# Four graph layers on one core: layernorms, splits and layer ends taken block by block, degrees as columns

**Profiler page.** One profiled execution on the slowest core, in us unless ns is written; L12 is line 12 of the kernel. 1 busy time (PEld: TensorE's weight loads), 2 busy tenths in 40 slices (PEclk: granted clock), 3 DMA queues, 4 the chain that ended last, 5 costly groups with the idle time before them and its releaser, 6 DMA issues.

```text
span 3116.7 us, 50171 instructions
## 1 busy us (share of the span) xinstructions
PE 2156.7 (69%) x13338; PEld 1827.3 (59%) x13339; DVE 1636.8 (53%) x4074; ACT 533.3 (17%) x1534; POOL 1639.0 (53%) x1623
## 2 busy tenths in 40 slices
PE   1888869686766666676666653577777777767773
PEld 1333339486455665665655552577767777767773
DVE  7888662634553434334343344555555555555556
ACT  3666643322200000000000001111111111111101
POOL 0000000000277777777777763777777777777750
PEclk7888879888866666666666765555555555555555
DMA  3000000000722222222222213222222222322210
GB/s 57 0 0 0 0 1 0 1 0 4 208 60 58 60 58 58 61 58 61 58 58 61 58 43 92 72 71 70 82 72 70 70 70 71 83 71 71 60 39 21
DMA packets 184999, 164.07 MB, mean 53 GB/s; under 512 B 136910, under 2 KB 151099, under 8 KB 184955
## 3 DMA queue, kind: packets, MB, share of 16 engines
q0 software_dynamic: 51584, 107.40, 14.6%
q1 hardware_dynamic: 133371, 56.12, 7.2%
HBM read 146.00 MB, written 17.41 MB: 52 GB/s over the span
## 4 chain that ended last, share of the span: by engine, by line
POOL 37%; PE 20%; issue 17%; DVE 9%; PEld 7%; DMA 4%; ACT 2%; ACTq 1%; DVEq 1%; SPq 0%; POOLq 0%; PEldq 0%
POOL arena L553 21%; POOL arena L571 16%; PE ps L1510 7%; PEld ps L1451 7%; PE ps L1607 6%; DMA arena<-tab,idx_two 3%; DVE arena L748 2%; PE ps L1608 2%; PE ps L1488 1%; ACT arena L639 1%; PE ps L1407 1%; DVE arena L1142 1%; ACTq L633 1%; DVE arena L1233 1%; DVE st L777 1%
## 5 line engine op out<-in xcount | busy, mean ns | idle before, releaser
L553 POOL DMA_INDIRECT arena<-tab,idx_two x806 | 774.9, 961 | 1076.2 <-issue 1070.7
L571 POOL DMA_INDIRECT arena<-tab,idx_two x806 | 862.4, 1070 | 302.2 <-issue 294.3
L1407 PE MATMUL ps<-arena 128*128 128x128 f32 x3224 | 679.9, 384 | 347.0 <-DMA arena<-tab,idx_two 240.8
L1407 PEld LDWEIGHTS ps<-arena 128*128 128x128 f32 x3224 | 600.4, 282 | 426.7 <-issue 426.7
L1607 PE MATMUL ps<-arena 128*128 128x128 f32 x1660 | 640.0, 490 | 95.0 <-DVE ps L1252 47.7
L893 DVE TENSOR_SCALAR arena<-wide,rel 128x256 f32<-128x256 f32 x806 | 251.6, 386 | 558.9 <-PE ps L1407 558.7
L1607 PEld LDWEIGHTS ps<-arena 128*128 128x128 f32 x1660 | 445.9, 329 | 111.1 <-issue 108.6
L1608 PEld LDWEIGHTS ps<-arena 128*128 128x128 f32 x1660 | 453.9, 333 | 0.0
L1608 PE MATMUL ps<-arena 128*128 128x4 f32 x1660 | 355.1, 284 | 0.0
L1510 PE MATMUL ps<-arena 128*128 128x350 bf16 x806 | 266.1, 480 | 68.3 <-ACT arena L639 42.6
L1142 DVE TENSOR_SCALAR arena<-wide,rel 128x256 f32<-128x256 f32 x806 | 254.8, 353 | 2.8
(11 more groups left out here) (225 smaller groups left out, 1856.6 us busy)
## 6 DMA issues: line engine op xcount, KB each, us to landing
arena<-tab,idx_two POOLq DMA_INDIRECT x1612, 2.5
arena<-dst_lo_row SPq DMA_DIRECT2D x31, 832.0 KB
tab<-arena SPq DMA_DIRECT2D x26, 512.0 KB, 2.6
arena<-in_edge_attr_dram SPq DMA_DIRECT2D x30, 208.0 KB, 3.8
tab<-arena SPq DMA_DIRECT2D x1, 1716.0 KB, 10.7
arena<-in_dst_dram SPq DMA_DIRECT2D x4, 338.0 KB
out_dram<-X SPq DMA_DIRECT2D x1, 896.0 KB
out_dram<-X SPq DMA_DIRECT2D x1, 640.0 KB
```

The lines of the kernel that those rows point to most:

```text
L553: pool.indirect_dma_start(out=xg[:, k, :], out_offset=None, in_=tab2, in_offset=bass.IndirectOffsetOnAxis(ap=idx_two[:, s, k:k + 1], axis= ...
L571: pool.indirect_dma_start(out=xg3[s][:, k, :], out_offset=None, in_=tab3, in_offset=bass.IndirectOffsetOnAxis(ap=idx_two[:, s, k:k + 1], a ...
L1407: return pe.matmul(acc[:, bass.ds(b * P + w * P, P)], one, xg[:, k, :], start=False, stop=False, skip_group_check=True)
```

**Starting point.**

| what | before |
|---|---|
| time, median of 3 (lowest to highest) | 3121.07 us (3117.03 to 3124.63) |
| profiled execution, its time / its span | 3118.49 / 3116.7 us |
| TensorE busy | 2156.7 us (69%) |
| VectorE busy | 1636.8 us (53%) |
| ScalarE busy | 533.3 us (17%) |
| GpSimd busy | 1639.0 us (53%) |
| longest in the chain that ended last | gathers of the layers three and four, 21% and 16% of the span |

**Reference program.**

```python
h = jnp.maximum(_layernorm(x), 0.0)
x = x + L0(h)   # degree-normalised sums over neighbours of h @ W, + b; a * gelu(gate)
h = jnp.maximum(_layernorm(x), 0.0)
x = x + L1(h)   # h + 0.5 * mean over neighbours of h
h = jnp.maximum(_layernorm(x), 0.0)
x = x + L2(h)   # relu(h @ Wself.T + b + mean over edges of (h @ Wrel[type])[src])
h = jnp.maximum(_layernorm(x), 0.0)
x = x + L3(h)   # attention over edges, 4 heads: segment max, exp, weighted sums;
                # + bias + h, layernorm * gamma + beta, elu
```

**Change tried.** The degrees come out of TensorE as columns (the slab is the stationary operand, a column of ones is moved), where they were one row that was then turned. A layernorm takes its mean and variance from one statistics instruction per block, and is applied as scale and shift per block or per group of blocks; the relu is moved to where the result is next read. The split of the tables in three parts is done two blocks at a time among the slab casts. The layer ends (residual, table of the fourth layer, the last layernorm with its elu and output) run per block or per group, over the 25 blocks that hold data. ScalarE loads the base of each store singly, behind the store before.

```diff
+G2 = (slice(0, 4), slice(4, 14), slice(14, LIVE))
+G3 = (slice(0, 4), slice(4, 10), slice(10, 18), slice(18, LIVE))
+G4 = (slice(0, 9), slice(9, 18), slice(18, LIVE))
+TABLE3 = (slice(0, 8), slice(8, 16), slice(16, 22), slice(22, LIVE))
...
+            for b in TABLE3:
+                sp.wait_ge(s_ae, LIVE + (b.stop + 1) // 2)
+                sp.wait_ge(s_of, OF["att"] + 2 + b.stop // 2)
+                sp.dma_start(tab3.rearrange("(b p) d -> p b d", p=P)[:, b, :], T3[:, b, 0:ROW]).then_inc(s_tabr, 16)
...
+            def load_base(i, p):
+                return nc.values_load_multi_w_load_instructions(
+                    base_row[0:1, bass.ds(i * NP + p, 1)],
...
             def store_pairs(i):
+                base = load_base(i, 0)
                 for p in range(NP):
-                    if p % 4 == 0:
-                        bases = nc.values_load_multi_w_load_instructions(
-                            base_row[0:1, bass.ds(i * NP + p, min(4, NP - p))],
...
-                    act.activation(count[:, :, bass.ds(bases[p % 4], W)],
+                    act.activation(count[:, :, bass.ds(base, W)],
...
+                    if p + 1 < NP:
+                        base = load_base(i, p + 1)
...
+            def group_var(layer, source, g):
+                for b in range(g.start, g.stop):
+                    last = dve.bn_stats(bs[:, b, :], source[:, b, :])
+                step(last)
+                stats_var(layer, g)
...
+            def normalised(layer, k, g):
+                group_scale(layer, k, g)
+                for b in range(g.start, g.stop):
+                    dve.tensor_scalar(Hn[:, b, :], X[:, b, :], st[:, 5, b:b + 1], st[:, 1, b:b + 1], ALU.mult, ALU.add).then_inc(s_hn, 1)
...
-            layernorm("ln0", "c0", cen)
-            mark("h0")
+            group_var(0, X, G1[0])
...
-            step(dve.tensor_copy(deg_row, ps[0:1, 0:BW]))
-            mark("deg_row")
-            step(dve.tensor_reduce(total[:, :], deg_row, AX.X, ALU.add))
+            step(dve.tensor_copy(deg[:, :], small[:, 0:NB]))
+            step(dve.tensor_reduce(total[:, :], deg[:, :], AX.X, ALU.add))
...
+            def split_two(n, z, k):
...
+                for b in blocks:
+                    then(scaled(n, z, b))
...
+                then(dve.tensor_scalar(parts[:, 0, cols], rows, 0.0, None, ALU.max))
+                then(dve.scalar_tensor_tensor(rest, rows, 0.0, parts[:, 0, cols], ALU.max, ALU.subtract))
+                then(dve.tensor_copy(parts[:, 1, cols], rest))
+                then(dve.tensor_tensor(rest, rest, parts[:, 1, cols], ALU.subtract))
+                then(dve.tensor_copy(parts[:, 2, cols], rest))
+                dve.sem_inc(s_parts, len(blocks))
...
+                    split_two(n, z, 0)
+                    for b in range(HI):
+                        cast_slab(n + 1, b)
+                        if 2 * b + 2 < LIVE:
+                            split_two(n, z, b + 1)
...
-            layernorm("ln1", "c1", Hn)
...
+                if b > 0:
+                    dve.wait_ge(s_xb, b)
+                    dve.bn_stats(bs[:, b - 1, :], X[:, b - 1, :])
...
-            layernorm("ln2", "c2", Hn, "h2")
+            for k in range(2):
+                group_var(2, X, G2[k])
+                normalised(2, k, G2[k])
...
                 take_relations(b)
+                if b == 2:
+                    group_var(2, X, G2[2])
+                if b == 6:
+                    normalised(2, 2, G2[2])
...
+            for k in range(2):
+                prepare(k)
+                normalised(3, k, G3[k])
...
-            layernorm("ln4", "c4", cen)
+            attended(0)
+            attended(1)
+            affine(0)
+            attended(2)
+            affine(1)
+            finish(0)
+            affine(2)
+            finish(1)
+            finish(2)
...
-                    for c in range(0, SLAB[h], BK):
-                        n = min(BK, SLAB[h] - c)
-                        o = h * SLAB[0] + c
-                        last = pe.matmul(ps[0:1, o:o + n], ones_b[:, :], slab_sets[s][h][:, c:c + n], start=False, stop=False,
+                    for c in range(0, SLAB[h], P):
+                        o = (h * SLAB[0] + c) // P
+                        last = pe.matmul(small[:, o:o + 1], slab_sets[s][h][:, c:c + P], ones_b[:, :], start=False, stop=False,
```

More of the change, by code:

```diff
@@ L56 @@
 W_ALL = 16 * 13
-OF = {"gcn": 0, "rel": NB, "att": 2 * NB, "end": 3 * NB}
+LIVE = 25
+OF = {"gcn": 0, "rel": LIVE, "att": 2 * LIVE, "end": 3 * LIVE}
 PARTS = (slice(0, 14), slice(14, NB))
+G1 = (slice(0, LIVE),)
+G2 = (slice(0, 4), slice(4, 14), slice(14, LIVE))
+G3 = (slice(0, 4), slice(4, 10), slice(10, 18), slice(18, LIVE))
+G4 = (slice(0, 9), slice(9, 18), slice(18, LIVE))
+TABLE3 = (slice(0, 8), slice(8, 16), slice(16, 22), slice(22, LIVE))
 FULL = N // P
@@ L72 @@
 STAGES = 3
-LIVE = 25
 PAIRS = K // 2
@@ L113, in dram @@
             return nc.dram_tensor(name, shape, dt, kind="Internal").ap()
-        tab = [dram(f"tab{n}", (NPAD, D)) for n in (0, 1)]
-        tab2 = dram("tab2", (NPAD * R, D))
-        tab3 = dram("tab3", (NPAD, ROW))
+        tab = [dram(f"tab{n}", (LIVE * P, D)) for n in (0, 1)]
+        tab2 = dram("tab2", (LIVE * P * R, D))
+        tab3 = dram("tab3", (LIVE * P, ROW))
         tabs = [tab[0], tab[1], tab2, tab3]
@@ L366, in build @@
         ready = {m: sem("ready_" + m) for m in (
[3 rows of a table removed]
-            "score_tables bases counted deg_row parts0 parts1 final").split()}
+            "pads_set index_rows index_cols att weights c0_var ln0_std h0_scale deg sqrt_deg table0 agg0 "
+            "c1_var ln1_std h1_scale table1 x2 c2_var ln2_std h2_scale x3 c3_var ln3_std h3_scale "
+            "dst_pads links level2 x4 c4_var ln4_std h4_scale affine elu_exp "
+            "score_tables bases counted row_degrees final").split()}
         block = ctx.enter_context(nc.Block())
@@ L452, in _ @@
             t2 = tab2.rearrange("(b p r) d -> b p (r d)", p=P, r=R)
-            for b in range(NB):
+            for b in range(LIVE):
                 sp.wait_ge(s_of, OF["rel"] + b + 3)
@@ L500, in _ @@
             lo_rows(IT - 1, 0)
-            for n, b in enumerate(PARTS):
+            for n, b in enumerate(G4):
                 sp.wait_ge(ready["final"], n + 1)
@@ L586, in mark, with elu_exponent, group_std, normalise @@
                 act.sem_inc(ready[name], 1)
[L588 to L596, removed]
+            def elu_exponent(k):
+                g = G4[k]
+                act.wait_ge(ready["affine"], k + 1)
+                step(act.activation(below[:, g, :], cen[:, g, :], ACT.Relu, scale=-1.0))
+                step(act.activation(agg[:, g, :], below[:, g, :], ACT.Exp, scale=-1.0))
+                mark("elu_exp")
+            def group_std(layer, groups, k):
+                g = groups[k]
+                act.wait_ge(ready[f"c{layer}_var"], k + 1)
+                step(act.activation(st[:, 3, g], st[:, 2, g], ACT.Sqrt))
+                mark(f"ln{layer}_std")
+            def normalise(layer, groups, b, out, source, kind):
+                for k, g in enumerate(groups):
+                    if b == g.start:
+                        act.wait_ge(ready[f"h{layer}_scale"], k + 1)
+                act.activation(out[:, b, :], source[:, b, :], kind, bias=st[:, 1, b:b + 1], scale=st[:, 5, b:b + 1]).then_inc(s_hn, 1)
             def copy_turned(n, b, slots):
-                act.wait_ge(s_tp, NB * n + b + 1)
+                act.wait_ge(s_tp, LIVE * n + b + 1)
                 if b > 1:
-                    act.wait_ge(s_mo, NB * n + b - 1)
-                act.activation(lt[:, b % 2, :], slots[b % len(slots)], ACT.Copy).then_inc(s_lt, 1)
+                    act.wait_ge(s_mo, LIVE * n + b - 1)
+                act.activation(lt[:, b % 2, :], slots[b % len(slots)], ACT.Copy if n == 0 else ACT.Relu).then_inc(s_lt, 1)
             def cast_slabs(n):
@@ L657, in _ @@
                 copy_turned(0, b, turned0)
-            for b in range(NB):
-                if b + 2 < NB:
+            for b in range(LIVE):
+                if b + 2 < LIVE:
                     copy_turned(0, b + 2, turned0)
@@ L662, in _ @@
                 act.activation(gl[:, b % 2, :], gated[b % 2][:, D:2 * D], ACT.Gelu).then_inc(s_ae0, 1)
-            std("c1", "ln1")
+            group_std(1, G1, 0)
             with act.If(fits > 0):
-                act.wait_ge(ready["parts1"], 1)
                 cast_slabs(2)
-            std("c2", "ln2")
+            for k in range(2):
+                group_std(2, G2, k)
             for b in range(2):
                 copy_turned(1, b, turned1)
-            for b in range(NB):
-                if b + 2 < NB:
+            for b in range(LIVE):
+                if b == 4:
+                    group_std(2, G2, 2)
+                if b + 2 < LIVE:
                     copy_turned(1, b + 2, turned1)
-                act.wait_ge(s_mo, NB + b + 1)
+                act.wait_ge(s_mo, LIVE + b + 1)
```

(223 more changed lines are left out.)

71 lines of the change are left out of this document (40 added, 31 removed), and 3 rows, old and new, of the table ready.

**Forecast.** The kernel was taken as a line of stages on one core, each waiting for the one before; -36 -10 -28 +2 -27 +1 -4 -11 -16 -12 = -141 gave 2,980 us, between 2,950 and 3,015, faster 0.96.

**After the run.** The edit saved 4.5% of the run time.

The changed kernel takes 2979.65 us (2978.68 to 2980.62, four runs) against 3119.05 us before, a ratio of 0.9551 with a 95% interval of 0.9535 to 0.9568. Its profiled span is 2978.8 us, 137.9 us shorter than the 3116.7 us before.

A forecast was written before the change was run, and what follows sets the result against it.

The forecast's parts named there:

- The base loads: Pair-counting stage: single loads behind each store bring it from 316 us near its TensorE time, about 280 us: -36 us.
- The gap before the first sums: Between degrees and first sums: degrees as columns and splitting two blocks at a time shrink 38 us to about 10: -28.
- From the first sums to the second: End of first sums to second sums: -30 us, from terms of -27, +1 and -4.
- The two passes ahead of the layer: After the first sums: fewer passes over them give -4 us.
- The gap behind the layer: Between the first layer and the second sums: 35 us shrink to about 8: -27.
- the statistics inside the layer's block loop: Inside the first layer: the statistics give back 1 us.
- The degree matmuls: Degree stage: the matmuls themselves may cost 2 us more.
- From the third sums to the gathers: 53 us there lose about 16, since the layernorm overlaps the blocks and the table leaves in four parts.
- The fourth layer's edges: Gathers of the fourth layer, a long stage: not touched by the change, difference 0.
- The start and the relations: Start: first layernorm no longer delays the pair-counting stage, -10 us. Relations: 28 us ahead shrink to about 13, net -11.
- The end: Last stretch of the kernel: its 53 us lose about 12.

**Why the prediction was right, and where its terms were off.**

The time, 2980 us forecast and 2979.65 measured, came out right as a sum, and the largest terms, the stores and the two gaps before the sums, rested on the right mechanism. That it came within 1 us was luck: single terms erred by up to 5 us, one had the wrong sign and one step was left at nothing, and the errors cancelled.

**Main cause.** Most of the gain of 139 us is waiting between engines that went away, not work: TensorE's busy time went from 2156.7 to 2133.5 us, VectorE's from 1636.8 to 1620.0. Three parts were put back into the changed kernel one at a time. Base loads of four instead of single ones cost 43.6 us (3023.2 us), scaling and splitting the tables ahead of the sums instead of beneath them 45.4 us (3025.0 us), degrees as a row that is turned 12.4 us (2992.0 us). The second figure is an upper one, as that kernel put 23.1 us of VectorE work ahead of the first sums, where the old kernel had 17.9. The three were not put back together. What the layernorms and layer ends gave, the rest, is read from the traces alone.

**The base loads (forecast -36 us, measured -40).** Right, and shown. A load of four bases takes 0.907 us on ScalarE's queue, longer than the store of 0.48 us that it runs beneath; a load of one takes 0.28 us and fits. With three loads of four and one of one per chunk the stage took 313 to 316 us, with thirteen singles 273, of which TensorE is busy 266. The same singles in bunches of four made it 376 us. So neither the count nor the size of loads alone decides, but how much of them stands between two stores. The forecast reckoned 0.4 us lost for each of the 93 long loads; putting them back lengthened the stage by 42.7 us, 0.46 us each. The changed kernel's line of base loads (ns min/median/max) and its chain of waits show the single load beneath a store (start, duration, what):

```profile
L658 ACTq TENSOR_LOAD <-base_row x403: 271/276/494, 65.1 to 338.2; - x135
```

```profile
132.52 0.06 ACT arena L669
132.58 0.11 issue
132.69 0.28 ACTq L658
...
133.20 0.47 ACT arena L669
```

From one store to the next there are 0.68 us (132.52 to 133.20), against 1.24 us over a long load (127.66 to 128.90 in the kernel with long loads). By the 907 ns of a load of four and the 280 ns of a load of one each further base costs (907 - 280) / 3 = 209 ns. The Trainium skill (Runtime: NRT & Kernel Launch, section Instruction fetch mechanics) puts the runtime's own register loads at about 200 ns for each register; the loads of this kernel agree.

**The clock is a follower.** TensorE's granted clock in this stage was 0.99 after, 0.84 before, 0.81 with long loads and 0.76 with bunches, yet its busy time was 266, 266, 268 and 271 us. Only the loads differ between the changed kernel and those with long loads or bunches, and the lower clock added at most 5 us of busy time where the stage grew by 43 and 103 us. So the clock did not lengthen the stage by more than that; it was lower in the kernels in which TensorE waited longer.

**The gap before the first sums (forecast -28 us, measured -29.9).** Right. The degrees without a row and turns are 12.4 us of it. In the traces the scaling and splitting ahead of the sums shrank from 17.9 us to 2.7 us, another 15.2: the rest of it now runs beneath sums that TensorE bounds, 105.6 us long as before (105.8), with VectorE's work in them doubled from 24.7 to 52.8 us.

**From the first sums to the second (forecast -30 us, measured -28.2).** The sum was near, its terms were not. The two passes ahead of the layer became one and took 3.6 us instead of 7.3, as forecast (-4). The gap behind the layer shrank by 29.8 us, from 34.9 to 5.1, where 27 were forecast. But the statistics inside the layer's block loop, forecast at 1 us, are the mis-sized term: VectorE paces that loop, its four operations per block take 1.11 us from block to block where three took 0.86, and the loop went from 26.0 to 31.3 us, 5.3 longer.

**The degree matmuls (forecast +2 us, measured -2.9 with the clearing of PSUM before them).** This term was wrong in sign. With wide matmuls the chain of waits ran through TensorE for the first half of the stretch, and ScalarE waited 2.0 us for them; TensorE was busy all 38.5 us. With the narrow ones it is busy 23.0 of 35.6 us, and ScalarE's casts, busy 34.4 us, hold the stretch alone. The size is less sure than the sign: the kernels with degrees as columns took 35.6 to 37.1 us here, the two with a row 37.8 and 38.5.

**From the third sums to the gathers (forecast -16 us, measured -11.1).** This term was mis-sized. Four groups each pay for their own small statistics operations, about 1.9 us a group in the trace, so VectorE still works 35.0 of 41.6 us, and the last group's blocks and its part of the table (3.9 us from issue to landing) stand behind them all.

**The fourth layer's edges (forecast as before, measured +3.1 us).** A step left out. The first gather now begins while VectorE still runs the two passes moved there from the end of the layer. Of the changed kernel, VectorE's operations and GpSimd's first gather, then the first gather of the kernel before (start, duration, idle time before in brackets):

```profile
1776.82 3.49 DVE L1215 SCALAR_TENSOR_TENSOR Hn<-Hn,vecs 128x3200 f32<-128x3200 f32 x1
1780.35 1.83 DVE L795 TENSOR_SCALAR X<-X 128x3200 f32<-128x3200 f32 x1
```

```profile
1779.27 3.02 POOL L586 DMA_INDIRECT arena<-tab,idx_two  x1 [45.61 <-issue]
```

```profile
1910.33 0.94 POOL L571 DMA_INDIRECT arena<-tab,idx_two  x1 [56.87 <-issue]
```

In the kernel before, the first gather took 0.94 us. Here it takes 3.02 us and ends at 1782.29, 0.11 us after the second pass (1782.18). That is 2.1 of the 3.1 us; where the rest comes from stays open. The four kernels of the experiments have the same passes, and their first gathers started at other points of them: they took 3.15 to 3.73 us, and each ended 0.11 to 0.12 us after the second pass. So the end of the passes sets the end of the gather; no run moved the passes away. The Trainium skill (SBUF — State Buffer, section SBUF: two separate sides) says that a VectorE operation in a two-port mode locks GpSimd out while GpSimd has to write the descriptors of a DMA that it issues; these rows agree in their timing, but do not show in which mode the passes ran.

**The start and the relations (forecast -10 and -11 us, measured -9.7 and -11.1).** Both came out as forecast; no run put these parts back alone.

**The end (forecast -12 us, measured -10.0).** The size was slightly off. Three groups overlap VectorE and ScalarE (busy 32.8 and 20.9 of 41.8 us, where they were busy 44.3 and 9.4 of 51.8), but the chain of waits still runs through VectorE nearly all the way, with about 2 us of small statistics operations for each group.

**What to carry to other kernels.**

Look between two instructions of the engine that paces a stage. Here stores that did not wait for TensorE followed each other after 0.63 to 0.73 us with one 0.28 us load beneath each, as without a load, after 1.24 us over a load of 0.91 us, and after 1.83 us over four short loads in a row; so many short loads spread out beat few long ones. Work that one engine does ahead of a stage bound by another can move into that stage, as long as the first block is ready early; here VectorE did twice the work beneath the first sums, and they took 105.6 us as against 105.8. Groups have a price of their own: each pays its fixed small operations again, here about 1.9 us on VectorE, which was the bottleneck.

**What was not expected of the hardware.**

Register loads on ScalarE's queue did not run back to back: four single loads of 0.28 us started 0.38 us apart, 1.42 us for four, where one load of four took 0.91 us. GpSimd's first gather of the fourth layer took 3.02 to 3.73 us in five traces with two VectorE passes beside it, and ended 0.11 to 0.12 us after them each time; with VectorE idle at its start it took 0.94 us. And 625 matmuls with one moving column, each with a weight load of its own, kept TensorE busy 23.0 us where 175 wide ones took 38.5 us, both with the clearing of PSUM, although the granted clock was 0.52 there (near the lower level) and 0.93 with the wide ones.
